# Chosen expert weights copied to a fixed place and held stationary in the expert stage

## What was changed

The 512 columns of first weights that a tile needs are copied to a fixed double buffer, half by ScalarE and half by VectorE; those two engines therefore load the experts' numbers into registers as well. TensorE takes the copied weights as the stationary operand, in four blocks of 128, and the turned rows as the moving one, so the hidden rows come out turned already; the two turns, their eviction and their semaphores are gone. The numbers are loaded fifteen at a time, before four. The turned hidden rows have a ring of three.

```diff
+HRING = 3
+REGS = 15
...
-            def hidden_out(j):
-                act.wait_ge(s_up, j + 1)
+            spots = [None] * REGS
+
+            def silu_weights(j):
+
+                if j % REGS == 0:
+                    spots[:] = nc.values_load_multi_w_load_instructions(whichi[0:1, j:j + REGS], engines=(mybir.EngineType.Activation,),
+                                                                        min_val=0, max_val=EXPERTS - 1)[1]
                 if j >= 2:
-                    act.wait_ge(s_zp, j - 1)
-                act.activation(hidT[:, j % 2, :], ps_u[j % 2][:, 0:FF], ACT.Copy).then_inc(s_ue, 1)
+                    act.wait_ge(s_hp, j - 1)
+                act.activation(w12c[:, j % 2, 0:FF], w12[:, bass.ds(spots[j % REGS] * (2 * FF), FF)], ACT.Copy).then_inc(s_wa, 1)
...
-            silu(0)
-            for j in range(SLOT_TILES):
-                if j + 1 < SLOT_TILES:
+            act.wait_ge(s_tab, 1)
+            act.wait_ge(s_w, 32)
+            for j in range(-2, SLOT_TILES + 1):
+                if j + 2 < SLOT_TILES:
+                    silu_weights(j + 2)
+                if 0 <= j + 1 < SLOT_TILES:
                     silu(j + 1)
-                hidden_out(j)
-                if j:
+                if j >= 1:
                     rows_out(j - 1)
-            rows_out(SLOT_TILES - 1)
...
             def hidden(j):
                 pe.wait_ge(s_xe, j + 1)
+                pe.wait_ge(s_wa, j + 1)
+                pe.wait_ge(s_wg, j + 1)
                 if j >= 2:
                     pe.wait_ge(s_hid, j - 1)
-                nc.tensor.matmul(ps_h[j % 2][:, :], xT[:, j % 2, :], w12[:, bass.ds(experts[j % 8] * (2 * FF), 2 * FF)], start=True, stop=True).then_inc(s_hp, 1)
-
-            def hidden_turned(j):
+                for k in range(2 * HALVES):
+                    last = nc.tensor.matmul(ps_h[j % 2][:, k * P:k * P + P], w12c[:, j % 2, k * P:k * P + P], xT[:, j % 2, :], start=True, stop=True)
+                last.then_inc(s_hp, 1)
+
+            def second(j):
                 pe.wait_ge(s_hid, j + 1)
-                if j >= 2:
-                    pe.wait_ge(s_ue, j - 1)
-                for k in range(HALVES):
-                    last = nc.tensor.transpose(ps_u[j % 2][:, k * P:k * P + P], hid[:, j % 2, k * P:k * P + P], ident[:, :])
-                last.then_inc(s_up, 1)
...
+            def gate_weights(j):
+
+                if j % REGS == 0:
+                    spots_of[:] = nc.values_load_multi_w_load_instructions(whichi[0:1, j:j + REGS], engines=(mybir.EngineType.DVE,),
+                                                                           min_val=0, max_val=EXPERTS - 1)[1]
+                if j >= 2:
+                    dve.wait_ge(s_hp, j - 1)
+                nc.vector.tensor_copy(w12c[:, j % 2, FF:2 * FF], w12[:, bass.ds(spots_of[j % REGS] * (2 * FF) + FF, FF)]).then_inc(s_wg, 1)
+
             def hidden(j):
                 dve.wait_ge(s_si, j + 1)
-                if j >= 2:
-                    dve.wait_ge(s_up, j - 1)
-                nc.vector.tensor_tensor(hid[:, j % 2, :], sh[:, j % 2, :], ps_h[j % 2][:, FF:2 * FF], ALU.mult).then_inc(s_hid, 1)
+                if j >= HRING:
+                    dve.wait_ge(s_zp, j - HRING + 1)
+                nc.vector.tensor_tensor(hidT[:, j % HRING, :], sh[:, j % 2, :], ps_h[j % 2][:, FF:2 * FF], ALU.mult).then_inc(s_hid, 1)
...
-            for j in range(SLOT_TILES):
+            dve.wait_ge(s_tab, 1)
+            dve.wait_ge(s_w, 32)
+            for j in range(-2, SLOT_TILES):
                 if j + 2 < SLOT_TILES:
+                    gate_weights(j + 2)
                     slots_out(j + 2)
-                if j + 1 < SLOT_TILES:
+                if 0 <= j + 1 < SLOT_TILES:
                     hidden(j + 1)
-                targets(j)
+                if j >= 0:
+                    targets(j)
```

More of the change, by code:

```diff
@@ L233, in build @@
         sh = ee[:, 1, :].rearrange("p (s n) -> p s n", s=2)
-        hid = aw[:, 0, 0:512].rearrange("p (s n) -> p s n", s=2)
-        hidT = aw[:, 1, 0:512].rearrange("p (s n) -> p s n", s=2)
+        hidT = aw[:, 0:2, :].rearrange("p a n -> p (a n)")[:, 0:HRING * FF].rearrange("p (s n) -> p s n", s=HRING)
+        w12c = ee[:, 2:4, :]
         yrow = aw[:, 2, 0:YRING * P].rearrange("p (s n) -> p s n", s=YRING)
@@ L246, in build @@
         ps_n, ps_p, ps_t, ps_y, side = ps[0:2], ps[2:4], ps[4:6], ps[6], ps[7]
-        ps_x, ps_h, ps_u, ps_z = ps[0:2], ps[2:4], ps[4:6], ps[6:8]
+        ps_x, ps_h, ps_z = ps[0:2], ps[2:4], ps[6:8]
         s_const, s_mod, s_modst, s_modld = sem("consts_loaded"), sem("mod_done"), sem("mod_stored"), sem("mod_loaded")
@@ L279, in build @@
         s_xp, s_xe, s_hp, s_si, s_hid = sem("slots_turned"), sem("slots_evicted"), sem("hidden_product"), sem("silu_ready"), sem("hidden_ready")
-        s_up, s_ue, s_zp, s_ze, s_idu = sem("hidden_turned"), sem("hidden_evicted"), sem("expert_product"), sem("expert_rows"), sem("targets_ready")
+        s_wa, s_wg, s_zp, s_ze, s_idu = (sem("silu_weights_copied"), sem("gate_weights_copied"), sem("expert_product"), sem("expert_rows"),
+                                         sem("targets_ready"))
         s_ys = [sem(f"expert_scattered{n}") for n in range(YRING)]
@@ L1139, in hidden @@
                 pe.wait_ge(s_xe, j + 1)
+                pe.wait_ge(s_wa, j + 1)
+                pe.wait_ge(s_wg, j + 1)
                 if j >= 2:
                     pe.wait_ge(s_hid, j - 1)
-                nc.tensor.matmul(ps_h[j % 2][:, :], xT[:, j % 2, :], w12[:, bass.ds(experts[j % 8] * (2 * FF), 2 * FF)], start=True, stop=True).then_inc(s_hp, 1)
-            def hidden_turned(j):
+                for k in range(2 * HALVES):
+                    last = nc.tensor.matmul(ps_h[j % 2][:, k * P:k * P + P], w12c[:, j % 2, k * P:k * P + P], xT[:, j % 2, :], start=True, stop=True)
+                last.then_inc(s_hp, 1)
+            def second(j):
                 pe.wait_ge(s_hid, j + 1)
-                if j >= 2:
-                    pe.wait_ge(s_ue, j - 1)
-                for k in range(HALVES):
-                    last = nc.tensor.transpose(ps_u[j % 2][:, k * P:k * P + P], hid[:, j % 2, k * P:k * P + P], ident[:, :])
-                last.then_inc(s_up, 1)
-            def second(j):
-                pe.wait_ge(s_ue, j + 1)
                 if j >= 2:
@@ L1156, in second @@
                 for k in range(HALVES):
-                    last = nc.tensor.matmul(ps_z[j % 2][:, 0:C], hidT[:, j % 2, k * P:k * P + P], w3[:, bass.ds(experts[j % 8] * (HALVES * C) + k * C, C)],
-                                            start=(k == 0), stop=(k == HALVES - 1))
+                    last = nc.tensor.matmul(ps_z[j % 2][:, 0:C], hidT[:, j % HRING, k * P:k * P + P],
+                                            w3[:, bass.ds(experts[j % (2 * REGS)] * (HALVES * C) + k * C, C)], start=(k == 0), stop=(k == HALVES - 1))
                 last.then_inc(s_zp, 1)
-            experts = [None] * 8
+            experts = [None] * (2 * REGS)
             pe.wait_ge(s_tab, 1)
@@ L1165, in _ @@
             for j in range(-2, SLOT_TILES + 1):
[L1166 to L1169, removed]
+                if (j + 2) % REGS == 0 and j + 2 < SLOT_TILES:
+                    n = (j + 2) % (2 * REGS)
+                    experts[n:n + REGS] = nc.values_load_multi_w_load_instructions(whichi[0:1, j + 2:j + 2 + REGS], engines=(mybir.EngineType.PE,),
+                                                                                   min_val=0, max_val=EXPERTS - 1)[1]
                 if j + 2 < SLOT_TILES:
@@ L1173, in _ @@
                     hidden(j + 1)
-                if 0 <= j < SLOT_TILES:
-                    hidden_turned(j)
                 if 0 <= j - 1 < SLOT_TILES:
@@ L1447, in slots_out @@
                 nc.vector.tensor_copy(xT[:, j % 2, :], ps_x[j % 2][:, 0:P]).then_inc(s_xe, 1)
+            spots_of = [None] * REGS
+            def gate_weights(j):
+                if j % REGS == 0:
+                    spots_of[:] = nc.values_load_multi_w_load_instructions(whichi[0:1, j:j + REGS], engines=(mybir.EngineType.DVE,),
+                                                                           min_val=0, max_val=EXPERTS - 1)[1]
+                if j >= 2:
+                    dve.wait_ge(s_hp, j - 1)
+                nc.vector.tensor_copy(w12c[:, j % 2, FF:2 * FF], w12[:, bass.ds(spots_of[j % REGS] * (2 * FF) + FF, FF)]).then_inc(s_wg, 1)
             def hidden(j):
                 dve.wait_ge(s_si, j + 1)
-                if j >= 2:
-                    dve.wait_ge(s_up, j - 1)
-                nc.vector.tensor_tensor(hid[:, j % 2, :], sh[:, j % 2, :], ps_h[j % 2][:, FF:2 * FF], ALU.mult).then_inc(s_hid, 1)
+                if j >= HRING:
+                    dve.wait_ge(s_zp, j - HRING + 1)
+                nc.vector.tensor_tensor(hidT[:, j % HRING, :], sh[:, j % 2, :], ps_h[j % 2][:, FF:2 * FF], ALU.mult).then_inc(s_hid, 1)
             def targets(j):
```

(13 more changed lines are left out.)

## The program it belongs to

```python
scores = jnp.einsum('btd,ed->bte', x, gate_w)              # 8 experts
topk_scores, topk_idx = jax.lax.top_k(scores, TOP_K)       # TOP_K = 2
topk_probs = jax.nn.softmax(topk_scores, axis=-1)
...
h12 = jnp.einsum('btd,ehd->bteh', x, w12)                  # D = 128, 2H = 512
h1, h2 = (h12[..., :H], h12[..., H:])                      # H = 256
hidden = jax.nn.silu(h1) * h2
expert_out = jnp.einsum('bteh,edh->bted', hidden, w3)
y = jnp.sum(total_probs[..., None] * expert_out, axis=-2)
```

## Where the time went without the edit

| what | value |
|---|---|
| profiled execution, its own time | 1385.59 us |
| its span | 1383.8 us |
| instructions in the span | 34816 |
| PE busy over the span | 82% |
| PE busy from 1200 to 1250 us (expert stage) | 45.40 of 50.00 us |
| DVE, ACT, POOL busy in the same 50 us | 18.54, 26.84, 25.07 us |
| granted TensorE clock in the same 50 us | 1.00 |
| silu, L860, ScalarE | 383 ns each |
| rows out, L873, ScalarE | 367 ns each |
| target numbers, L1460, VectorE | 147 ns each |
| scatter, L710, GpSimd | 958 ns each |

### Profiler output for the unedited kernel

How to read it: one execution, slowest core, us unless ns; L and a number is a source line. 1 busy time by engine, 2 the same in 40 slices (tenths; PEclk the granted TensorE clock), 3 DMA queues, 4 the chain that set the end, 5 groups by cost and what they waited for, 6 DMA issues and landing times. The chain is left out here.

```text
span 1383.8 us, 34816 instructions
## 1 busy us (share of the span) xinstructions
PE 1132.3 (82%) x11182; PEld 782.6 (57%) x11339; DVE 1042.0 (75%) x2316; ACT 932.8 (67%) x1906; POOL 704.7 (51%) x903
## 2 busy tenths in 40 slices
PE   2699989998998989899899989989920999999940
PEld 1466656666665666666566666666620556565530
DVE  4599899899989989998998999889842333333336
ACT  1488887888788778878878887788700455555520
POOL 3444167458447635844774584453426354454530
PEclk9999999999999999999999999999955999999985
DMA  6546455446645644554554454454411262222237
GB/s 217 145 121 171 108 146 158 123 119 172 140 127 161 157 116 115 170 144 128 154 159 121 119 167 131 122 150 114 151 56 49 76 190 72 72 71 70 70 119 269
DMA packets 213344, 181.27 MB, mean 131 GB/s; under 512 B 147632, under 2 KB 183344, under 8 KB 212272
## 3 DMA queue, kind: packets, MB, share of 16 engines
q1 hardware_dynamic: 204496, 161.12, 41.9%
q0 software_dynamic: 8672, 17.92, 3.8%
HBM read 96.86 MB, written 82.12 MB: 129 GB/s over the span
## 5 line engine op out<-in xcount | busy, mean ns | idle before, releaser
L782 ACT ACTIVATE ee<-ps,f 128x512 f32<-128x512 f32 x512 | 354.3, 692 | 123.8 <-remote 64.4
L1304 DVE TENSOR_TENSOR aw<-dq,ks 128x520 f32<-128x520 int32 x512 | 417.8, 816 | 0.0
L1294 DVE SCALAR_TENSOR_TENSOR dq<-ps,ee 128x512 int32<-128x512 f32 x512 | 350.4, 685 | 48.6 <-PE ps L990 40.1
L998 PE MATMUL ps<-ident,aw 128*128 128x128 f32 x2048 | 315.3, 277 | 40.6 <-ACT att L790 21.6
L998 PEld LDWEIGHTS ps<-ident,aw 128*128 128x128 f32 x2048 | 239.9, 141 | 185.3 <-issue 65.6
L790 ACT ACTIVATE att<-ps 128x512 f32<-128x512 f32 x512 | 309.8, 605 | 19.8 <-PE ps L998 16.8
L990 PE MATMUL ps<-cn,ptt 128*128 128x512 bf16 x512 | 195.8, 383 | 27.8 <-issue 12.1
L607 POOL COPY kn<-kn 128x256 f32<-128x256 f32 x64 | 25.4, 397 | 360.0 <-DVE kn L1284 355.0
L710 POOL DMA_INDIRECT y_scratch<-aw,idu x135 | 129.3, 958 | 136.3 <-ACT aw L873 127.9
L576 POOL DMA_INDIRECT slot_scratch<-hrow,spotu x128 | 140.1, 1095 | 44.5 <-issue 33.4
L1453 DVE TENSOR_TENSOR aw<-ee,ps 128x256 f32<-128x256 f32 x135 | 56.8, 421 | 136.0 <-ACT ee L860 105.9
(11 more groups left out here) (174 smaller groups left out, 1694.3 us busy)
## 6 DMA issues: line engine op xcount, KB each, us to landing
k_scratch<-kn SPq DMA_DIRECT2D x64, 512.0 KB, 3.2
ka<-e_scratch SPq DMA_DIRECT2D x64, 512.0 KB
ks<-k_scratch SPq DMA_DIRECT2D x128, 130.0 KB
e_scratch<-kr SPq DMA_DIRECT2D x128, 126.0 KB, 3.5
dl<-slot_scratch SPq DMA_DIRECT2D x135, 65.0 KB
att<-y_scratch SPq DMA_DIRECT2D x16, 512.0 KB, 5.2
xc<-in_x SPq DMA_DIRECT2D x8, 512.0 KB, 6.1
h_scratch<-hx SPq DMA_DIRECT2D x16, 256.0 KB, 4.0
```

The source lines that it names most:

```text
L782: act.activation(ee[:, T % ERING, :], ps_p[T % 2][:, :], ACT.Relu, scale=f27[:, i % 2, r, h:h + 1]).then_inc(s_e, 1)
L998: last = nc.tensor.transpose(bank[:, j * P:j * P + P], aw[:, T % RING, o:o + P], ident[:, :])
L1294: nc.vector.scalar_tensor_tensor(dq[:, T % DRING, o:o + 512], ps_n[T % 2][:, :], SCALE, ee[:, T % ERING, :], ALU.mult, ALU.add).then_inc(s ...
L1304: nc.vector.tensor_tensor(aw[:, T % RING, :].rearrange("p (g k) -> p g k", k=8), dq[:, T % DRING, :].rearrange("p (g k) -> p g k", k=8), r ...
```

## On the chip

The kernel now needs 3.4% more time.

The changed kernel takes 1430.75 us (median; 1427.61 to 1433.92) against 1382.74 us for the kernel before on the same chip: a ratio of 1.034, 95% interval 1.0322 to 1.0358, so 48 us slower. The profiled execution has a span of 1426.2 us where the one of before had 1383.8.

A forecast was written before the change was run, and what follows sets the result against it. The prediction took TensorE to bound the last 135 slot tiles: 1384 us, less 30 for the removed turns, less 12 for fewer load stops, plus 3 for the ring through ScalarE and VectorE, gave 1345 us, range 1325 to 1366.

The forecast's parts named there:

- TensorE's stream sets the pace: In the last 135 slot tiles TensorE is the bound; a tile's stream takes 1.64 us before, 1.42 us after.
- leaving out two turns shortens it: On TensorE, removing the two turns of the inner rows saves 0.22 us a tile, 30 us over 135 tiles.
- four blocks of stationary weights would add nothing to the stream: In TensorE's first product, more weight loads cost nothing, as L1157 changes weights every 128 columns at 0.11 us an instruction.
- the price of a stop: TensorE's halts to load experts' numbers: 34 of 1.0 us become nine of 2.4 us, a gain of 12 us.
- Both ends: Nine TensorE halts for loads: 9 us in all if cost is fixed, 34 us if 0.25 us a number.
- The upper end: A TensorE load costs 0.25 us a number, so fifteen take 3.8 us and nine such halts 34 us.
- the ring through ScalarE and VectorE: Silu, product, cast, weight copy, eviction, then first product two tiles later: about 2.9 us for two tiles; charged 3 us.
- The way to slower that was named: Loads cost by the number, halts of three engines don't coincide: 103 us against 34 + 30 won, 1423 us; slower: chance 0.05.

## Afterwards

### Why the prediction was wrong

The forecast was 1345 us, 3% faster; measured were 1430.75 us, 3.4% slower. The main cause is the way the experts' numbers are loaded: a group of fifteen, each number followed by a range check in the sequencer, stops TensorE for 4.7 to 7.0 us and lets its clock fall to half. With the range checks alone left out the changed kernel took 1376.17 us beside 1373.78 for the kernel before (ratio 1.0011), and the kernel before with nothing but its TensorE loads put into groups of fifteen took 1417.63 us (ratio 1.0331). Over the 120 tiles counted in the two traces the shorter stream gave 22 us, the stops took 38 us more than before, and waits that were new took 25 us. Without range checks the stops cost 31 us, about as much as in the kernel before (32.5), and the waits, still 24 us, used up the stream's gain, so that kernel was level and not faster.

- That TensorE's stream sets the pace, and that leaving out two turns shortens it: right. An undisturbed tile went from 1.635 to 1.45 us (forecast 1.42). That four blocks of stationary weights would add nothing to the stream was nearly right: with one wide product in their place, in kernels with fixed experts, an undisturbed tile took 1.41 us instead of 1.45. In the changed kernel a weight load follows the other every 0.112 us. The Trainium skill, "TensorE: Matmul & The Clock Gate", section "LDWEIGHTS (loading the stationary operand)", gives the time of a load as its columns divided by 1.2, so 107 ns for 128 (an estimate from that page); the 0.112 us between two loads comes near it, though a single load's record lasts 0.19 us. Over 120 tiles the stream gave 22 us; the forecast was 30 us for all 135.
- The step that failed: the price of a stop. The forecast let 34 stops of 1.0 us become nine of 2.4 us, the middle between a stop of fixed cost (1.0 us) and one that grows with the numbers (3.8 us), and so booked a gain of 12 us. Measured were 6.8 us each beyond a normal tile, and 2.1 us more behind each, in tiles that ran in part at half clock; so 8.8 us. Both ends were too low. The upper end took the 1.0 us that was seen for four numbers as all that four cost; the records show 0.33 us of load and four range checks of 0.28 us, 1.45 us, of which part was hidden behind queued matmuls. With fifteen there is as much to hide behind and 8.0 us to hide (3.68 + 4.36).
- The load grew by more than the number of numbers: 0.33 us for four, 3.7 us for most groups of fifteen, 1.6 to 1.9 us for the groups that began at the numbers 0, 60 and 120. That is 0.08 us a number in groups of four, 0.25 in the long groups and 0.11 to 0.12 in the short ones, from a table in on-chip memory. The Trainium skill, "Runtime: NRT & Kernel Launch", section "Instruction fetch mechanics", gives about 200 ns a register for a load from HBM, even in bulk, which would be 3.0 us for fifteen (an estimate from that page). No load measured here is from HBM; the long groups lie somewhat above that figure, the others well below it.
- The clock was not in the forecast at all. In the kernel before it stood at 1.00 from 1100 to 1280 us, with stops of about 1 us; behind a stop of 7.0 us it was 0.50, and eight instructions took 2.04 instead of 1.06 us. Without range checks the longer stops were 2.4 to 2.65 us, and behind three of these six it still fell to half for a while.
- The second step that failed: the ring through ScalarE and VectorE was charged 3 us, by its durations. These were near enough (415 and 298 ns for the copies, 378 and at most 421 assumed), but 25 us were lost over 96 tiles, because ScalarE began up to 1.8 us after TensorE's product, and VectorE up to 0.8 us after TensorE's turn, had ended by the trace's model. In 20 of the 21 late cases ScalarE began 0.02 us after TensorE's semaphore was raised, so it was the raising that came late. With the loads gone and the experts fixed, the tiles still took 1.77 us instead of 1.45; with one wide product instead of four short ones 1.68, and without the copies 1.75. The kernel before had no such waits even with its loads in groups of fifteen (0.4 us in the tiles away from the stops). The size of this term is shown, its mechanism isn't.
- The way to slower that was named, a cost by the number of 3.8 us a stop with the stops of three engines that do not coincide, gave 1423 us and came near the measured time by luck. The three engines' stops did lie over each other (TensorE idle to 1175.59, VectorE to 1176.48, ScalarE to 1176.58), and TensorE's loads alone were enough for the loss.

### What to carry to other kernels

What a sequencer does between its instructions (loads of registers, range checks of what was loaded) can stand on the path of an engine that streams, and the profile showed it only as "issue", 7.0 us at a time: look for the register instructions in the trace, and price a load by its numbers and their range checks, not by the gap that one small group leaves. Here groups of four hid part of their 1.45 us behind queued work, where a group of fifteen had 8.0 us to hide, and each stop of 4.7 to 7.0 us also cost TensorE half its clock for a while. Where the values are clamped when the table is made, as here, the range checks can be left out: that took the changed kernel from 3.4% slower to level (ratio 1.0011). What the same would give in the kernel before, with its groups of four, was not tried.

### What was not expected of the hardware

- A load of fifteen numbers took 1.58 to 1.87 us when the group began at the numbers 0, 60 and 120 of the table, and 3.68 to 3.78 us otherwise, on TensorE; ScalarE and VectorE show the same (1.44 to 1.70 and 3.25 to 3.40; 1.55 to 1.90 and 3.40 to 3.51), and so do the other kernels with such groups. Counted from the start of the table these three starts lie at multiples of 16 bytes, the others don't, and the groups of four, mostly 0.33 us each, do too; that this is the reason wasn't tried.
- A range check is not small: 0.22 us a number on ScalarE, 0.28 on TensorE and VectorE, in two instructions.
- Idle stretches of nearly the same length were followed by either clock: in the kernel without range checks TensorE's clock fell to half behind stops of 2.48, 2.63 and 2.65 us and stayed up behind stops of 2.37, 2.59 and 2.64 us.
- When TensorE runs tile after tile without the turns, its completions reach ScalarE up to 1.8 us late and VectorE up to 0.8, in clumps: for 12 of the 21 late silus of the changed kernel the next product's semaphore rose 0.19 us behind, though the products lie 1.45 us or more apart. In the kernel before, at 1.635 us a tile, silus started 0.04 us after their product (median) and 1 of 119 late. Why this is so stays open.
